# The attention loop of a two-layer block: splitting row maxima on GpSimd, copying them on ScalarE, and regrouping the value products

## The chip, the cores and the metric

One core of a Trainium2 chip runs the whole kernel. The metric is device time in microseconds (us) of one execution, the median over several runs. Engines are named as in the profile: PE is TensorE (PEld its weight loads), DVE is VectorE, ACT is ScalarE, POOL is GpSimd, SP is SyncE, which issues most transfers.

## The reference

The input is x of 2 sequences x 512 tokens x 128 features and one condition vector per sequence. A first layer (a gated linear recurrence and a gated MLP, with weights rounded to -1, 0, 1 and activations rounded to 8 bits) is followed by the layer that the change touches, causal attention with 16 heads of 8 features:

```python
qkv = (x @ Wqkv).reshape(b, t, 3, H, hd).transpose(2, 0, 3, 1, 4)
q, k, v = (qkv[0], qkv[1], qkv[2])
scores = jnp.einsum('bhqd,bhkd->bhqk', q, k) * hd ** (-0.5)
causal = jnp.tril(jnp.ones((t, t), bool))
scores = jnp.where(causal, scores, -jnp.inf)
attn = jax.nn.softmax(scores, axis=-1)
out = jnp.einsum('bhqk,bhkd->bhqd', attn, v)
out = out.transpose(0, 2, 1, 3).reshape(b, t, c)
return out @ Wproj + bproj
```

After it come the residual, a layer norm and an MLP with Gelu. Modulation by the condition vector stands around both halves.

## The kernel before

Everything is one program with an order written out by hand for each engine; engines meet at semaphores. There is no planner: each engine runs its own list in order, and waits on counters.

Attention works in 8 **groups** of four heads (`N_GROUPS`; two sequences, four groups each). Queries and keys are held as three bf16 parts each, stacked along the partitions of `QS` and `KS`: 48 rows for the products, and three more rows of `QS` for the negated row maxima, so that the second product gives score minus maximum directly. A group passes through these stages, spread over four steps of the loop over `n`:

1. **Scores for the maxima** (`score_item`, lines 1462 to 1464). Twelve items, 0 to 11, over four query tiles: 0 to 3 hold two heads each, 4 to 7 one head with 384 keys, 8 to 11 one head with 512 keys. They rotate through three PSUM banks together with the transposed maxima (`S_BANKS`, `NUMBER`): use k needs use k-3 read out.
2. **Row maxima** (`row_maxima`, line 1172, DVE): one reduction for each item.
3. **Split** (`split_maxima`, lines 1182 to 1186, DVE): a chain of four small instructions on 128x16, each of which waits for the one before, turns the group's maxima into three bf16 parts in `nmpart`.
4. **Transpose** (`maxima`, line 1474, PE), **copy** to SBUF (`copy_maxima`, line 1193, DVE, into `nmT`), and two transfers on SP's queue (line 354) into `QS`.
5. **Second scores and exponentials** (`exp_slot`): five slots (0 to 4) of two heads or tiles on PE (lines 1502, 1505, 1508), each followed by an exponential of 128x1024 on ACT (line 730) into `PT`.
6. **Values** (`values`, line 1522, PE): for each of four key tiles (0, 1, 3, 2 in this order) eight fp32 passes for four heads, which lie in four column groups of PE; all into PSUM bank 6.
7. **Value transposes**: ACT copies bank 6 to `pvs` (line 738), PE transposes it back into bank 6 (`values_rows`, line 1327), DVE divides (`divide`, lines 1201 and 1202). The next group's first values wait for the division (`attn_ready`), since they write the same bank.

In step n, PE's list is: scores of group n, item by item, with the transposes of maxima n-1 behind item 2, slot 3 of group n-2 behind item 1, value transposes of n-3 behind item 3, slot 4 of n-2 behind item 4, values of n-2 behind items 5, 6, 7 and 10, slots 0, 1, 2 of n-1 behind items 7, 9 and 11. DVE's list has the reductions, the copy of maxima n-1 behind item 2, the division n-3 behind item 3, and the split of n at the step's end. ACT's list has the copy to `pvs`, then slots 3 and 4 of n-2, then 0, 1, 2 of n-1. POOL has no work between about 164 us and 244 us. The order on PE is this:

```python
E_OLD = {1: 3, 4: 4}
E_NEW = {7: 0, 9: 1, 11: 2}
PV_AT = {5: 0, 6: 1, 7: 3, 10: 2}
PV_SLOTS = {0: 2, 1: 4, 3: 4, 2: 5}
```

Of the kernel before, what the change touches and what calls it, by code (L numbers as in the profile page):

```python
# [26 lines left out]
BF16 = mybir.dt.bfloat16  # L27
# [69 lines left out]
def _rotation():  # L97


    order = []  # L100
    for n in range(N_GROUPS + 1):
        for i in range(len(S_ITEMS)):
            if n < N_GROUPS:
                order.append((n, i))
            if i == 2 and n >= 1:
                order.append((n - 1, "maxima"))
    return {what: k for k, what in enumerate(order)}


NUMBER = _rotation()  # L110
S_BANKS = (4, 5, 7)

# [7 lines left out]
E_NEW = {7: 0, 9: 1, 11: 2}  # L120
PV_AT = {5: 0, 6: 1, 7: 3, 10: 2}
PV_SLOTS = {0: 2, 1: 4, 3: 4, 2: 5}
# [6 lines left out]
    "m_q", "m_q_act", "m_root", "m_ssq", "m_tr", "m_xq", "main_magic", "main_ready", "main_rounded", "masks_ready",  # L129
    "minv_ready", "mod_copied", "mod_pe", "mod_ready", "mx_ready", "niT_pe", "ni_ready", "nm_ready", "o_ready",  # L130
    "p_ready", "par_ready", "part0", "part1", "part2", "pr_pe", "prod_ready", "pv_pe", "pv_ready", "qk_pe",
# [7 lines left out]
def build(nc, x, cond_w, wa4, cond_rows, main_w, l1_w, bcast_rows, cols, rows1, consts, out):  # L139
    with ExitStack() as ctx:  # L140
# [188 lines left out]
        def _(sp):  # L329
# [20 lines left out]
            for n in range(B * NG):  # L350
                b, g = divmod(n, NG)
                sp.wait_ge(S["s_used"], NUMBER[n, "maxima"] + 1)
                for half in range(2):
                    sp.dma_start(QS[b][half * ROWS + SROWS:half * ROWS + XROWS, 2 * g:2 * g + 2, :],
                                 nmT[n % 2][half * 3 * HG // 2:(half + 1) * 3 * HG // 2, :]
                                 ).then_inc(nm_stacked[n % 2], 16)
                if n < 2:
                    stack_parts(sp, 1, 0, ((0,), (1, 2))[n])
# [8 lines left out]
        def _(pool):  # L367
# [93 lines left out]
            for b in range(B):  # L461
                nc.gpsimd.tensor_tensor(xs[:, tiles(b), :], xs[:, tiles(b), :], over_tiles(bproj_g[:, b, :]), ALU.add
                                        ).then_inc(S["biased"], 1)
            for b in range(B):
                pool.wait_ge(S["ln_var"], 3 * B + b + 1)
                root(rstd[:, tiles(b)], veps[:, tiles(b)]).then_inc(S["ln_root"], 1)

                pool.wait_ge(S["xhat_ready"], B + b + 1)
                nc.gpsimd.tensor_tensor(xs[:, tiles(b), :], xs[:, tiles(b), :], over_tiles(b2_g[:, b, :]), ALU.add
                                        ).then_inc(S["biased"], 1)  # L470
# [3 lines left out]
        def _(act):  # L474
# [250 lines left out]
            def exp_slot(n, s):  # L725
                if s == 0 and n >= 2:
# [4 lines left out]
                                     ).then_inc(S["p_ready"], 1)  # L731

            for n in range(N_GROUPS + 3):
                if n >= 3:
                    act.wait_ge(S["pv_pe"], n - 2)
                    if n >= 5:
                        act.wait_ge(S["at_pe"], n - 4)
                    nc.scalar.activation(pvs[(n - 3) % 2][:, :], bank(6), ACT.Copy).then_inc(S["pv_ready"], 1)
                for lag, slots in ((2, (3, 4)), (1, (0, 1, 2))):
                    if 0 <= n - lag < N_GROUPS:  # L740
                        for s in slots:
                            exp_slot(n - lag, s)
                            if n == N_GROUPS and s == 0:
                                columns_of_attention(0)
            modulate_columns(0, 1)
# [16 lines left out]
        def _(dve):  # L762
# [403 lines left out]
            def row_maxima(n, i):  # L1166

                qt, h0, nh = S_ITEMS[i]
                k = NUMBER[n, i]
                w = (qt + 1) * P  # L1170
                dve.wait_ge(S["s_pe"], k + 1)
                V.tensor_reduce(negmax[n % 2][:, qt, h0:h0 + nh],  # L1172
                                bank(S_BANKS[k % 3])[:, 0:nh * w].rearrange("p (h w) -> p h w", w=w),
                                AX.X, ALU.max, negate=True).then_inc(S["s_used"], 1)

            def split_maxima(n):

                nm = negmax[n % 2][:, :, :].rearrange("p t (a h) -> p t a h", a=2)
                left = nmrest[:, :, :].rearrange("p t (a h) -> p t a h", a=2)
                pt = nmpart[n % 2]  # L1180
                dve.wait_ge(S["s_used"], NUMBER[n, len(S_ITEMS) - 1] + 1)
                then(V.tensor_copy(pt[:, :, :, 0, :], nm))
                then(V.tensor_tensor(left, nm, pt[:, :, :, 0, :], ALU.subtract))
                then(V.tensor_copy(pt[:, :, :, 1, :], left))
                V.tensor_tensor(pt[:, :, :, 2, :], left, pt[:, :, :, 1, :], ALU.subtract
                                ).then_inc(S["nm_ready"], 1)

            def copy_maxima(n):
                k = NUMBER[n, "maxima"]
                dve.wait_ge(S["s_pe"], k + 1)  # L1190
                if n >= 2:
                    dve.wait_ge(nm_stacked[n % 2], 32 * (n // 2))
                V.tensor_copy(nmT[n % 2][:, :], bank(S_BANKS[k % 3])[0:3 * HG, 0:L // 2].bitcast(BF16)
                              ).then_inc(S["s_used"], 1)

# [18 lines left out]
            for n in range(N_GROUPS + 3):  # L1214
                for i in range(len(S_ITEMS)):
# [4 lines left out]
                    if n == 0 and i == 5:  # L1220
                        split_last(1)
                    if i == 2 and 1 <= n <= N_GROUPS:
                        copy_maxima(n - 1)
                    if i == 3 and n >= 3:
# [3 lines left out]
                if n == N_GROUPS + 1:  # L1228
                    ln_apply(list(range(NT)), 3 * B + 1, S["xhat_ready"])
                if n < N_GROUPS:  # L1230
                    split_maxima(n)
            add_attention(1)
# [11 lines left out]
        def _(pe):  # L1244
# [197 lines left out]
            project_rows(1)  # L1442

            def score_item(n, i):

# [3 lines left out]
                w = (qt + 1) * P  # L1449
                if k >= 3:  # L1450
                    pe.wait_ge(S["s_used"], k - 2)
                if i == 0 and n < PICKED:
# [14 lines left out]
            def maxima(n):  # L1467

                k = NUMBER[n, "maxima"]
                pe.wait_ge(S["s_used"], k - 2)  # L1470
                pe.wait_ge(S["nm_ready"], n + 1)
# [91 lines left out]
            for n in range(N_GROUPS + 3):  # L1563
                for i in range(len(S_ITEMS)):
# [8 lines left out]
                    if i == 2 and 1 <= n <= N_GROUPS:  # L1573
                        maxima(n - 1)
                    if i in E_OLD and 2 <= n <= N_GROUPS + 1:
                        exp_slot(n - 2, E_OLD[i])
                    if i in E_NEW and 1 <= n <= N_GROUPS:
                        exp_slot(n - 1, E_NEW[i])
                    if i == 3 and n >= 3:
                        values_rows(n - 3)  # L1580
                    if i in PV_AT and 2 <= n <= N_GROUPS + 1:
                        values(n - 2, PV_AT[i])
                    if n == N_GROUPS and i == 7:
                        pe.wait_ge(S["s_used"], NUMBER[N_GROUPS - 1, "maxima"] + 1)
                        columns_of_attention(0)
# [87 lines left out]
```

## Time and profile before

| what | before |
|---|---|
| runs | 270.01, 270.11, 271.88 us; median 270.11 us |
| profiled execution's own time | 272.03 us |
| its span, first to last instruction | 270.2 us |
| busy: PE, PEld | 163.4 us (60%), 101.4 us (38%) |
| busy: DVE, ACT, POOL | 190.4 us (70%), 144.2 us (53%), 77.4 us (29%) |
| chain that ended last, by engine | DVE 40%, PE 37%, POOL 6%, ACT 5%, issue 5%, DMA 4% |
| attention loop | from 153 us to about 249 us |
| mean granted TensorE clock | 0.842 of full speed |

The table is an average over the whole program, in which the first layer takes the first 137 us. For the change the middle of the attention loop matters, where one step follows another at equal spacing. The page's row of the granted clock shows full speed there; just before it, from about 169 to 179 us, the lower level stands (0.5 to 0.7 in slices of 6.75 us).

### The profile page before, as it was taken

To read this page: it belongs to the slowest core of one execution; us is meant where nothing else is said; L and a number is where in the kernel's file an instruction comes from. 1 tells how busy PE (TensorE), PEld (TensorE's weight loads), DVE (VectorE), ACT (ScalarE), POOL (GpSimd) and SP (SyncE) were. 2 spreads that over 40 slices of the span, in tenths; PEclk is the share of its full clock that TensorE was granted. 3 is DMA by queue.
4 is the path that set the end of the run, shared out by engine and by line. 5 is a ranking of instruction groups with operands and counts; after the bars stand their busy time and mean duration, and the time that the engine had idled before them with its cause. 6 is when DMAs were issued, how large, how long until landed. Compare 5 with 4: busy or idle time off the path is not lost.

```text
span 270.2 us, 4240 instructions
## 1 busy us (share of the span) xinstructions
PE 163.4 (60%) x1515; PEld 101.4 (38%) x1519; DVE 190.4 (70%) x530; ACT 144.2 (53%) x315; POOL 77.4 (29%) x90
## 2 busy tenths in 40 slices
PE   0222137907632400630846967898998998796985
PEld 0102034606521300300833524645545545453654
DVE  0688787899996798497588578759778878614411
ACT  3455769277796403594414542536545645775431
POOL 6243612235306334297015972000000000003110
PEclk9999999965575555595779977579999999999999
DMA  5995000000000000000000450321000000000011
GB/s 141 417 428 235 1 0 0 0 0 4 0 0 1 0 0 0 0 1 0 2 0 32 101 95 11 60 46 20 5 2 4 2 4 2 2 5 0 2 39 39
DMA packets 4491, 11.50 MB, mean 43 GB/s; under 512 B 1267, under 2 KB 2644, under 8 KB 3828
## 3 DMA queue, kind: packets, MB, share of 16 engines
q1 hardware_dynamic: 3510, 10.04, 11.1%
q0 software_dynamic: 960, 1.19, 2.1%
q8 instruction: 12, 0.20, 0.3%
q14 instruction: 9, 0.07, 0.1%
HBM read 8.24 MB, written 0.52 MB: 32 GB/s over the span
## 4 chain that ended last, share of the span: by engine, by line
DVE 40%; PE 37%; POOL 6%; ACT 5%; issue 5%; DMA 4%; SPq 1%; DVEq 0%
DVE negmax L1172 8%; PE ps L1522 6%; PE ps L1327 5%; PE ps L1462 4%; POOL uh L444 4%; PE ps L1552 3%; PE ps L1558 3%; DMA cw<-in_cond_w 2%; PE ps L1502 2%; DVE xhat L833 2%; DVE u L990 2%; PE ps L1409 2%; DVE mx L1073 2%; DVE bnst L820 2%; DMA QS<-nmT 1%
## 5 line engine op out<-in xcount | busy, mean ns | idle before, releaser
L1172 DVE TENSOR_REDUCE negmax<-ps 128x1 f32<-128x384 f32 (+3 forms) x96 | 52.9, 595 | 17.8 <-PE ps L1464 17.7
L730 ACT ACTIVATE PT<-ps 128x1024 f32<-128x1024 f32 x40 | 40.7, 1025 | 36.7 <-PE ps L1508 36.3
L377 POOL TENSOR_TENSOR rstd<-veps,mhalf 128x4 f32<-128x4 f32 x8 | 8.3, 1034 | 116.5 <-DVE veps L827 116.5
L1462 PE MATMUL ps<-KS,QS 48*128 48x384 bf16 (+3 forms) x128 | 33.9, 333 | 1.1 <-DVE negmax L1172 0.8
L1327 PE MATMUL ps<-k_f,u 128*128 128x128 f32 x40 | 10.0, 425 | 33.2 <-ACT u L642 23.4
L1502 PE MATMUL ps<-QS,KS 51*128 51x512 bf16 (+3 forms) x128 | 24.9, 319 | 0.9 <-DMA QS<-nmT 0.9
L1463 PE MATMUL ps<-k_b 64*128 64x128 bf16 x128 | 25.1, 234 | 0.0
L1522 PE MATMUL ps<-PT,V 128*9 128x512 f32 (+3 forms) x256 | 23.3, 448 | 1.9 <-ACT PT L730 1.2
L1464 PE MATMUL ps<-k_b 64*128 64x64 bf16 x128 | 22.2, 199 | 0.0
L1327 PEld LDWEIGHTS ps<-k_f,u 128*128 128x128 f32 x40 | 7.6, 220 | 35.2 <-DVE u L990 27.8
L1462 PEld LDWEIGHTS ps<-KS,QS 48*128 48x128 bf16 x128 | 11.1, 97 | 20.3 <-DVE negmax L1172 14.2
L1508 PE MATMUL ps<-k_b 64*128 64x128 bf16 x128 | 18.6, 225 | 0.0
L1505 PE MATMUL ps<-k_b 64*128 64x64 bf16 x128 | 17.8, 198 | 0.0
L377 POOL TENSOR_TENSOR rms<-vms,mhalf 128x4 f32<-128x4 f32 x10 | 10.2, 1032 | 21.0 <-DVE vms L964 20.8
L1464 PEld LDWEIGHTS ps<-k_b 64*128 64x128 bf16 x128 | 12.2, 105 | 5.5 <-issue 1.4
L323 POOL DMA_DIRECT2D KS<-part x24 | 13.4, 564 | 2.6 <-DVE part L1155 1.4
L1257 PE MATMUL ps<-k_f,cq 2*128 2x2 f32 x14 | 2.3, 248 | 18.9 <-DVE cq L853 18.9
L833 DVE TENSOR_SCALAR xhat<-xs,bnmv,rstd 128x128 f32<-128x128 f32 x32 | 10.8, 402 | 3.0 <-POOL rstd L377 2.9
L1386 PE MATMUL ps<-k_f,uh 128*128 128x128 f32 x32 | 5.9, 361 | 9.5 <-DVE uh L1125 9.5
L1463 PEld LDWEIGHTS ps<-k_b 64*128 64x128 bf16 x128 | 11.5, 101 | 0.0
L444 POOL TENSOR_TENSOR uh<-prod,brow 128x512 f32<-128x512 f32 x8 | 9.8, 1264 | 5.2 <-DVE prod L1112 5.2
L585 ACT ACTIVATE junk<-mx 128x128 f32<-128x128 f32 x16 | 4.7, 297 | 11.1 <-DVE mx L959 11.1
(207 smaller groups left out, 457.8 us busy)
## 6 DMA issues: line engine op xcount, KB each, us to landing
w<-in_wa SPq DMA_DIRECT2D x2, 1152.0 KB, 10.8
lw<-in_l_w SPq DMA_DIRECT2D x1, 1280.0 KB
brow<-in_bcast_rows SPq DMA_DIRECT2D x1, 1152.0 KB, 15.6
mw<-in_main_w SPq DMA_DIRECT2D x1, 1024.0 KB, 13.6
KS<-part POOLq DMA_DIRECT2D x12, 64.0 KB, 3.9
QS<-part SPq DMA_DIRECT2D x12, 64.0 KB
cw<-in_cond_w SPq DMA_DIRECT2D x1, 576.0 KB, 6.0
xs<-in_x SPq DMA_DIRECT2D x1, 512.0 KB, 7.6
```

The costliest lines, as they stand in the source:

```text
L377: return nc.gpsimd.tensor_tensor(r, v, mhalf[0:v.shape[0], 0:v.shape[-1]], ALU.pow)
L444: nc.gpsimd.tensor_tensor(uh[b][:, t, :], prod[b][t % 2][:, :], brow_of("nm2"), ALU.mult).then_inc(S["uh_raw"], 1)
L730: nc.scalar.activation(PT[n % 2][:, s, :], bank(2 * (use % 2), 2), ACT.Exp).then_inc(S["p_ready"], 1)
L1172: V.tensor_reduce(negmax[n % 2][:, qt, h0:h0 + nh], bank(S_BANKS[k % 3])[:, 0:nh * w].rearrange("p (h w) -> p h w", w=w), AX.X, ALU.max, n ...
L1327: ins = T.transpose(dst[:, tok(t)], src(t), ident)
L1462: T.matmul(dst, QS[b][rows, h, tok(qt)], KS[b][rows, h, 0:w], start=True, stop=False)
L1463: T.matmul(dst[:, w - P:w], k_of("pickLo", r), k_of("maskQlo", r), start=False, stop=False)
L1464: ins = T.matmul(dst[:, w - P // 2:w], k_of("pickHi", r), k_of("maskQhi", r), start=False, stop=True)
L1502: T.matmul(dsts[half], KS[b][rows, h, tok(kt)], QS[b][rows, h, kt * P:L], start=True, stop=False)
L1505: T.matmul(dsts[half][:, 0:P // 2], k_of("pickLo", r), k_of("maskKlo", r), start=False, stop=False)
L1508: ins = T.matmul(dsts[half][:, 0:P], k_of("pickHi", r), k_of("maskKhi", r), start=False, stop=True)
L1522: ins = T.matmul(bank(6)[32 * j:32 * j + HD + 1, kt * P:L], V1[b][:, kt, g * HG + j, :], src, start=(kt == 0), stop=(kt == 2))
```

## The change

It touches stages 3, 4, 6 and 7 only. The four split instructions move from DVE's list to POOL's, which gets a loop over the eight groups between its bias additions and its last square roots. The copy to `nmT` moves from DVE to ACT, between slots 3 and 4 of the older group. SP, and the PE uses behind the maxima's bank, wait for a new counter (`nm_copied`). The value transposes go from behind score item 3 to directly behind the maxima transposes, ahead of item 3. The value products go from four places to two: key tiles 0 and 1 behind item 5, tiles 3 and 2 behind slot 1 and item 9. DVE's place for the division (behind the reduction of item 3) stays.

```diff
-PV_AT = {5: 0, 6: 1, 7: 3, 10: 2}
+PV_AT = {5: (0, 1), 9: (3, 2)}
@@ sync
-                sp.wait_ge(S["s_used"], NUMBER[n, "maxima"] + 1)
+                sp.wait_ge(S["nm_copied"], n + 1)
@@ gpsimd
+            def split_maxima(n):
+
+                nm = negmax[n % 2][:, :, :].rearrange("p t (a h) -> p t a h", a=2)
+                left = nmrest[:, :, :].rearrange("p t (a h) -> p t a h", a=2)
+                pt = nmpart[n % 2]
+                pool.wait_ge(S["s_used"], len(S_ITEMS) * (n + 1))
+                nc.gpsimd.tensor_copy(pt[:, :, :, 0, :], nm).then_inc(S["nm_hi"], 1)
+                pool.wait_ge(S["nm_hi"], n + 1)
+                nc.gpsimd.tensor_tensor(left, nm, pt[:, :, :, 0, :], ALU.subtract).then_inc(S["nm_left"], 1)
+                pool.wait_ge(S["nm_left"], n + 1)
+                nc.gpsimd.tensor_copy(pt[:, :, :, 1, :], left).then_inc(S["nm_mid"], 1)
+                pool.wait_ge(S["nm_mid"], n + 1)
+                nc.gpsimd.tensor_tensor(pt[:, :, :, 2, :], left, pt[:, :, :, 1, :], ALU.subtract
+                                        ).then_inc(S["nm_ready"], 1)
+
+            for n in range(N_GROUPS):
+                split_maxima(n)
@@ scalar
+            def copy_maxima(n):
+                k = NUMBER[n, "maxima"]
+                act.wait_ge(S["s_pe"], k + 1)
+                if n >= 2:
+                    act.wait_ge(nm_stacked[n % 2], 32 * (n // 2))
+                nc.scalar.activation(nmT[n % 2][:, :], bank(S_BANKS[k % 3])[0:3 * HG, 0:L // 2].bitcast(BF16), ACT.Copy
+                                     ).then_inc(S["nm_copied"], 1)
+
...
-                for lag, slots in ((2, (3, 4)), (1, (0, 1, 2))):
-                    if 0 <= n - lag < N_GROUPS:
-                        for s in slots:
-                            exp_slot(n - lag, s)
-                            if n == N_GROUPS and s == 0:
-                                columns_of_attention(0)
+                if 2 <= n <= N_GROUPS + 1:
+                    exp_slot(n - 2, 3)
+                if 1 <= n <= N_GROUPS:
+                    copy_maxima(n - 1)
+                if 2 <= n <= N_GROUPS + 1:
+                    exp_slot(n - 2, 4)
+                if 1 <= n <= N_GROUPS:
+                    for s in range(3):
+                        exp_slot(n - 1, s)
+                        if n == N_GROUPS and s == 0:
+                            columns_of_attention(0)
@@ vector
+                if n >= 2 and i == 0:
+                    dve.wait_ge(S["nm_ready"], n - 1)
                 dve.wait_ge(S["s_pe"], k + 1)
...
-                    if i == 2 and 1 <= n <= N_GROUPS:
-                        copy_maxima(n - 1)
                     if i == 3 and n >= 3:
                         divide(n - 3)
...
-                if n < N_GROUPS:
-                    split_maxima(n)
@@ tensor
+            def bank_free(k):
+
+                if k >= 3 and USES[k - 3][1] == "maxima":
+                    pe.wait_ge(S["nm_copied"], USES[k - 3][0] + 1)
+                elif k >= 3:
+                    pe.wait_ge(S["s_used"], SCORES[k - 3])
+
...
                     if i == 2 and 1 <= n <= N_GROUPS:
                         maxima(n - 1)
+                    if i == 2 and n >= 3:
+                        values_rows(n - 3)
                     if i in E_OLD and 2 <= n <= N_GROUPS + 1:
                         exp_slot(n - 2, E_OLD[i])
                     if i in E_NEW and 1 <= n <= N_GROUPS:
                         exp_slot(n - 1, E_NEW[i])
-                    if i == 3 and n >= 3:
-                        values_rows(n - 3)
                     if i in PV_AT and 2 <= n <= N_GROUPS + 1:
-                        values(n - 2, PV_AT[i])
+                        for kt in PV_AT[i]:
+                            values(n - 2, kt)
                     if n == N_GROUPS and i == 7:
-                        pe.wait_ge(S["s_used"], NUMBER[N_GROUPS - 1, "maxima"] + 1)
+                        pe.wait_ge(S["nm_copied"], N_GROUPS)
                         columns_of_attention(0)
```

`USES` is the list of the rotation's uses in order, `SCORES[k]` how many of the first k+1 of them are score items, so that `s_used` now counts reductions alone.

## Rows read from the trace of the kernel before

**Rows 1.** Windows: busy us (instructions) of PE, PEld, DVE, ACT, POOL; clock, DMA.
```profile
191.92:201.66 9.74, 9.05 (x138) 5.06 (x136) 7.86 (x19) 5.68 (x7) 0.00 (x0) 1.00 0.01 4
```

**Rows 2.** Chain that ended last: start us, us, what.
```profile
185.90 0.39 PE ps L1474 x4
...
195.64 0.39 PE ps L1474 x4
...
201.66 2.50 DVE negmax L1172 x4
...
224.85 0.39 PE ps L1474 x4
...
234.35 0.40 PE ps L1474 x4
```

**Rows 3.** Timeline of PE, one step: start us, us, engine, line, tile.
```profile
195.64 0.39 PE L1474 MATMUL ps<-k_b,nmpart 128*12 128x128 bf16 x4 [0.60 <-DVE negmax L1172]
195.97 0.28 PE L1462 MATMUL ps<-KS,QS 48*128 48x256 bf16 x1
...
196.47 0.66 PE L1327 MATMUL ps<-k_f,pvs 128*128 128x128 f32 x4
197.06 0.33 PE L1462 MATMUL ps<-KS,QS 48*128 48x384 bf16 x1
...
198.06 1.05 PE L1522 MATMUL ps<-PT,V 128*9 128x512 f32 x8
...
199.39 0.83 PE L1522 MATMUL ps<-PT,V 128*9 128x384 f32 x8
...
201.15 0.40 PE L1462 MATMUL ps<-KS,QS 48*128 48x512 bf16 x2
...
201.47 0.39 PE L1502 MATMUL ps<-QS,KS 51*128 51x512 bf16 x2
```

**Rows 4.** Timeline of DVE, the same step.
```profile
196.76 0.67 DVE L1172 TENSOR_REDUCE negmax<-ps 128x2 f32<-128x512 f32 x1
197.36 0.23 DVE L1201 RECIPROCAL rden<-ps 128x16 f32<-128x16 f32 x1
197.62 0.29 DVE L1202 TENSOR_TENSOR attn<-ps,rden 128x128 f32<-128x128 f32 x1
197.83 1.01 DVE L1172 TENSOR_REDUCE negmax<-ps 128x1 f32<-128x384 f32 x2
```

**Rows 5.** Timeline of DVE and PE, first two groups.
```profile
164.65 0.18 DVE L1182 CAST nmpart<-negmax 128x16 bf16<-128x16 f32 x1
...
165.85 0.58 PE L1474 MATMUL ps<-k_b,nmpart 128*12 128x128 bf16 x4 [0.61 <-DVE negmax L1172]
...
175.13 0.59 PE L1474 MATMUL ps<-k_b,nmpart 128*12 128x128 bf16 x4
...
177.74 1.89 PE L1522 MATMUL ps<-PT,V 128*9 128x512 f32 x8
```

**Rows 6.** Timeline of DVE, ACT and PE, last maxima.
```profile
233.76 0.59 ACT L738 ACTIVATE pvs<-ps 128x512 f32<-128x512 f32 x1
...
234.77 0.41 DVE L1193 COPY nmT<-ps 12x512 bf16<-12x512 bf16 x1 [0.57 <-PE ps L1474]
...
236.09 1.69 PE L1522 MATMUL ps<-PT,V 128*9 128x512 f32 x16 [0.27 <-DVE attn L1202]
237.93 0.39 PE L1502 MATMUL ps<-QS,KS 51*128 51x512 bf16 x2 [0.15 <-DMA QS<-nmT]
```

**Rows 7.** Groups of POOL by form: busy us, mean ns of one, idle before.
```profile
L462 POOL TENSOR_TENSOR xs<-xs,bproj_g 128x512 f32<-128x512 f32 x2 | 2.5, 1271 | 0.0
...
L424 POOL TENSOR_TENSOR bproj_g<-brow,gates 128x128 f32<-128x128 f32 x2 | 0.9, 459 | 0.0
...
L369 POOL MEMSET mhalf<- 128x8 f32 x1 | 0.1, 101 | 0.0
```

**Rows 8.** Timeline of DVE and POOL around one root, early in the kernel.
```profile
15.10 0.14 DVE L843 TENSOR_SCALAR cs<-cs 2x1 f32<-2x1 f32 x1 [0.23 <-ACT junk L501]
...
15.32 0.55 POOL L377 TENSOR_TENSOR cs<-cs,mhalf 2x1 f32<-2x1 f32 x1 [6.53 <-DVE cs L843]
...
15.98 0.15 DVE L850 SCALAR_TENSOR_TENSOR cs<-cs 2x1 f32<-2x1 f32 x1 [0.55 <-POOL cs L377]
```

More of the change, by code:

```diff
@@ L106, in _rotation @@
                 order.append((n - 1, "maxima"))
-    return {what: k for k, what in enumerate(order)}
-NUMBER = _rotation()
+    return order
+USES = _rotation()
+NUMBER = {what: k for k, what in enumerate(USES)}
+SCORES = [sum(i != "maxima" for _, i in USES[:k + 1]) for k in range(len(USES))]
 S_BANKS = (4, 5, 7)
@@ L129 @@
     "m_q", "m_q_act", "m_root", "m_ssq", "m_tr", "m_xq", "main_magic", "main_ready", "main_rounded", "masks_ready",
-    "minv_ready", "mod_copied", "mod_pe", "mod_ready", "mx_ready", "niT_pe", "ni_ready", "nm_ready", "o_ready",
+    "minv_ready", "mod_copied", "mod_pe", "mod_ready", "mx_ready", "niT_pe", "ni_ready", "nm_copied", "nm_hi", "nm_left", "nm_mid", "nm_ready", "o_ready",
     "p_ready", "par_ready", "part0", "part1", "part2", "pr_pe", "prod_ready", "pv_pe", "pv_ready", "qk_pe",
@@ L1174, in row_maxima @@
                                 AX.X, ALU.max, negate=True).then_inc(S["s_used"], 1)
[L1176 to L1194, printed above, removed]
             def divide(n):
@@ L1449, in score_item @@
                 w = (qt + 1) * P
-                if k >= 3:
-                    pe.wait_ge(S["s_used"], k - 2)
+                bank_free(k)
                 if i == 0 and n < PICKED:
@@ L1469, in maxima @@
                 k = NUMBER[n, "maxima"]
-                pe.wait_ge(S["s_used"], k - 2)
+                bank_free(k)
                 pe.wait_ge(S["nm_ready"], n + 1)
```

## The prediction

> **What bounds the kernel now.** I first read the windows of one step of the attention loop: PE is busy 9.05 of 9.74 us, DVE 7.86, ACT 5.68, POOL not at all [rows 1]. So PE is nearly full, DVE has slack in the mean, and the question is where PE's missing 0.69 us go. The chain of waits gives the rhythm: the maxima transposes (L1474) start at 185.90, 195.64, ... 224.85, that is four steps of 9.74 us, and then 234.35, a step of 9.50 [rows 2]. I call the start of these transposes T and count from T = 195.64. In PE's timeline 0.60 us of idle time stand before them, put down to a DVE reduction [rows 3]. The chain says how: DVE reduces items 8 to 11 without a break from T+6.02 to T+8.52 [rows 2], does the four split instructions, and only then reduces item 0 of the next group, which the transposes' bank also waits for. From the end of reduction 11 to the next T there are 9.74 - 8.5 = 1.24 us. A step is thus "T to the end of reduction 11" (8.5) plus "maxima to transposes" (1.24), and PE could arrive 0.6 earlier.
>
> **The change, part by part.** Call L the time from the end of reduction 11 to the transposes under the change. The new step is R + L, with R the new time from T to the end of reduction 11, as long as PE comes no later.
>
> *R, by walking one step.* Transposes to the next instruction 0.33, score item 3 0.50, value transposes 0.59 [rows 3]. Now the value transposes come second: item 3 starts at 0.33 + 0.59 = 0.92 instead of 0.33. Before, its matmuls were long done when DVE came free for reduction 3 at T+1.12; now DVE waits for PE: item 3 ends about 0.57 after its start (1.49; a two-head item's own length plus mask products, an estimate from the 0.50 spacing), reduction 3 starts at 1.50, and reciprocal and product follow it at the same distances as before, which are 0.60 and 0.86 [rows 4], so the division ends at 1.50 + 0.86 + 0.29 = 2.65. Values of tile 0 started 0.15 after the division's end (198.06 against 197.91 [rows 3, 4]): now T+2.80 instead of T+2.42. Moving the transposes up without the division moving costs 0.38 here, though PE's work is the same.
>
> Tiles 0 and 1 then run as one burst. The rows show 1.05 and 0.83 apart [rows 3] and 1.69 for both together [rows 6], which is 0.19 less. The burst ends at 4.49. Items 6 and 7 follow as a pair in two row halves, as items 8 and 9 do now: 0.32 to the next instruction [rows 3]. From a pair's first start to the first reduction are 201.66 - 201.15 = 0.51 [rows 2, 3]. So reductions 6 and 7 run from about 4.92 to 5.93 (two at 0.51, [rows 4]). Slot 0, items 8 and 9 and slot 1 end near 5.9: 4.74 plus 0.32 for the pair and some 0.4 for each slot (201.47 and its length 0.39 [rows 3], estimate). Tiles 3 and 2 run in about 0.8, items 10 and 11 start near 6.65, and reduction 10 is due at 5.93 + 1.25 = 7.18: they are in time. So the four last reductions are unbroken, 2.50 [rows 2], and R = 5.93 + 2.50, about 8.4 against 8.5. The two bursts gain what the late division costs, and hardly more. DVE loses four instructions of 0.18 [rows 5] and a copy of 0.41 [rows 6]; these 1.1 us buy nothing in R, since DVE waits for PE at item 6.
>
> *L.* DVE to POOL is 0.08 (15.24 to 15.32), and from the end of a POOL instruction to a waiting DVE one 0.11 (15.87 to 15.98) [rows 8]; I take 0.11 for each of the three waits of POOL for itself (no row shows one; bounds: 0.04, as DVE's own waits, by the spacing 0.21 of 0.18-long instructions, and 0.3) and 0.14 from POOL to PE. That makes 0.55 + 4d, with d the length of a split instruction on POOL. No row has POOL at 128x16. The rows 128x128 (0.459) and 128x512 (1.271) lie on a line of 2.11 ns an element over 0.189 us [rows 7]; at 16 elements d = 0.223. Bounds: 0.10, the small memset, which reads nothing, and 0.459, eight times the elements [rows 7]. I take 0.223, since 16 elements are near the line's foot: L = 0.55 + 0.89 = 1.45.
> The Trainium skill (GPSIMD Engine Reference, section 3.1) speaks against the move: an elementwise tensor_tensor is 1.96 times slower on GpSimd than on the Vector engine, and GpSimd has two software dispatch hops where the other has one; by that figure d would be 0.35, L 1.93 and the kernel about 4 us slower. No run here shows it yet at this size.
>
> *Step by step.* First group: the first split begins at 164.65, T is 165.85 [rows 5], so L replaces 1.2. Second: T moves along. Third: step 2 runs at the lower clock level up to about the end of its first values (1.89 instead of 1.05 [rows 5]) and has no division to wait for; with the burst from 177.74 the pair 6, 7 starts near 180.2, reduction 11 ends near 184.2 instead of 184.66, and T = 185.90 comes at 184.2 + L: L - 1.7. Then four times (8.4 + L - 9.74) = 4 (L - 1.34), and the last 8.4 + L - 9.50 = L - 1.1. Sum: 7 L - 9.36. With L = 1.45 that is **+0.8 us**. The two ends of d give L = 0.95 and -2.7, L = 2.39 and +7.4.
>
> *The copy on ACT.* The nearest row is 0.59 for 128x512 from PSUM, against 0.41 on DVE [rows 6]. In steady steps it lies behind slot 3's exponential and ends near T+1.1; before, DVE delivered at T+1.19; item 5 asks for it only near T+2 and slot 0 for the transfers near T+4.7, which take 2.7 after the copy. Free, with 0.6 to spare. At the last group slot 0 does wait for the transfer (0.15 [rows 6]): +0.18 there, and -0.15 from tiles 3 and 2 in one burst. Together nothing. Behind the waiting copy stands slot 4's exponential, due later; SP's queue has nothing else by then. POOL's own list gets 8 waits, and its next root is due at 244, after the last split at 234.
>
> The sum stands against the span of 270.2, in an execution of 272.03 us; the median of the runs is 270.11. I add to the median: **270.9 us**.
>
> **Rivals.**
> (A) *POOL becomes the bound*, slower. Place: the four dependent instructions between reduction 11 and L1474. Every 0.1 in d costs 0.4 in L and 2.8 us in all. It decides (beyond 1%, 2.7 us) from L = 1.72, d = 0.29. For: strided 4-dimensional operands, bf16 results, a wait of POOL on itself at each step. Against: the line's foot. Halfway between the line and the 128x128 row, d = 0.34, L = 1.91: +4.0, **274.1 us**. The factor of the page named above lands at the same place.
> (B) *Really faster*: d near the memset's 0.10 and L at 0.95 gives -2.7, **267.4 us**; or DVE's freed 1.1 us let it work ahead so that R falls below 8.4. For: PE has 0.6 idle us to give back each step, six times. Against: four dependent instructions took 1.0 us on DVE already, and the division holds PE up.
> (C) *The clock.* The lower level stands from 169 to 179 us; if PE's changed gaps there lengthen it by a step, its fp32 values at 1.89 instead of 1.05 and the rest in proportion cost 2 to 4 us, **273 us**; a shorter one gives back as much less often.
> (D) *Nothing happens*: the split on POOL takes as on DVE, L near 1.3, total within 0.5 us. It lies inside the forecast.
>
> **How the numbers follow.** A measurement of this kernel tells about 1% (2.7 us) from no change. Forecast with (D), L from 1.0 to 1.7: 0.50, own range 268 to 273.4. (A) 0.31, (C) 0.06 on the slow side; (B) and a shorter low clock 0.13. So faster 0.13, same 0.50, slower 0.37. The range reaches down to (B)'s value, 267.3, and up to d = 0.42, that is L = 2.23 and +6.2, 276.3.
>
> **What would show it.** Right: 32 POOL instructions of about 0.22 us in `nmpart` and `nmrest`, T spaced at 9.85 us in the middle, idle time before L1474 put down to POOL's `nmpart` and near 0.8 us, a second idle time of some 0.4 before the first values put down to `attn`, values in pieces of 1.69 and about 0.85, DVE busy 6.7 us a step. Wrong: the division not waited for (then R is below 8.4), POOL instructions of 0.3 or more (rival A), T spaced at 9.1 (PE full, rival B), or a low clock beyond 180 us.

## The result, and the profile after

The changed kernel is slower by a little under 1%: 272.03 us (median of 20 runs, 270.47 to 273.67) against 269.75 us before (median of 20 runs, 268.48 to 271.88). The ratio is 1.0087, 95% interval 1.0071 to 1.0103: +2.3 us where +0.8 us was forecast.

The profiled executions are no fair pair for the total. That of before took 272.03 us, 2.3 above its median, and that of the changed kernel 273.67, 1.6 above its own. (Of one experiment, s_rows, the profiled execution was a slow one, with a granted clock of 0.5 to 0.6 through the whole attention loop, so its step is read from a second run of the kernel, s_rows_again.) So I compare steps. T is again the start of the maxima transposes, now L1490. The chain of waits of the changed kernel, with start, length, what:

```profile
184.30 0.38 PE ps L1490 x4
...
193.18 0.21 POOL nmpart L472
193.46 0.23 POOL nmrest L474
193.74 0.21 POOL nmpart L476
194.02 0.23 POOL nmpart L478
194.38 0.38 PE ps L1490 x4
...
224.60 0.38 PE ps L1490 x4
...
234.68 0.38 PE ps L1490 x4
```

These are four steps of 10.08 us and a last one of 10.08, where before had four of 9.74 and a last one of 9.50 [rows 2]. From the third T (184.30) to the eighth (234.68) that is 50.38 against 48.45 us, 1.93 more: 0.34 for each of the four, and 0.58 for the last. POOL's instructions take 0.20 and 0.22 us, 0.28 from start to start. One step in the windows view (columns as in [rows 1]):

```profile
194.38:204.46 10.08, 8.58 (x137) 5.16 (x138) 6.94 (x15) 6.09 (x8) 0.84 (x4) 1.00 0.01 3
```

DVE has lost 0.9 us of work a step and PE 0.5 us of busy time [rows 1], and the step is longer. Timeline of PE in the same step, answering to [rows 3] (the row marked PEld is a weight load):

```profile
194.38 0.38 PE L1490 MATMUL ps<-k_b,nmpart 128*12 128x128 bf16 x4 [0.65 <-POOL nmpart L478]
194.69 0.66 PE L1337 MATMUL ps<-k_f,pvs 128*128 128x128 f32 x4
195.28 0.28 PE L1478 MATMUL ps<-KS,QS 48*128 48x256 bf16 x1
...
197.21 1.69 PE L1538 MATMUL ps<-PT,V 128*9 128x512 f32 x16 [0.72 <-DVE attn L1216]
198.84 0.34 PE L1478 MATMUL ps<-KS,QS 48*128 48x384 bf16 x2
...
199.10 0.39 PE L1518 MATMUL ps<-QS,KS 51*128 51x512 bf16 x2
199.40 0.38 PE L1478 MATMUL ps<-KS,QS 48*128 48x512 bf16 x1
...
199.90 0.09 PEld L1478 LDWEIGHTS ps<-KS,QS 48*128 48x128 bf16 x1 [0.19 <-DVE negmax L1206]
199.91 0.39 PE L1478 MATMUL ps<-KS,QS 48*128 48x512 bf16 x1
...
200.62 0.84 PE L1538 MATMUL ps<-PT,V 128*9 128x128 f32 x16
201.39 0.40 PE L1478 MATMUL ps<-KS,QS 48*128 48x512 bf16 x2
```

Two stalls stand in brackets: 0.65 us for POOL's split, where before had 0.60 for DVE, and 0.72 us for the division, which is new. A third delay has no bracket in PE's own rows: items 8 and 9, which started as a pair before [rows 3], start at 199.40 and 199.91. The weight load of item 9 shows the reason: it waited for a DVE reduction, the one that frees item 9's bank. Timeline of DVE, answering to [rows 4]:

```profile
195.88 0.69 DVE L1206 TENSOR_REDUCE negmax<-ps 128x2 f32<-128x512 f32 x1 [1.42 <-PE ps L1480]
196.49 0.25 DVE L1215 RECIPROCAL rden<-ps 128x16 f32<-128x16 f32 x1
196.77 0.29 DVE L1216 TENSOR_TENSOR attn<-ps,rden 128x128 f32<-128x128 f32 x1
196.98 1.01 DVE L1206 TENSOR_REDUCE negmax<-ps 128x1 f32<-128x384 f32 x2
199.29 2.22 DVE L1206 TENSOR_REDUCE negmax<-ps 128x1 f32<-128x384 f32 x4 [1.30 <-PE ps L1480]
201.90 2.64 DVE L1206 TENSOR_REDUCE negmax<-ps 128x1 f32<-128x512 f32 x5 [0.39 <-PE ps L1480]
```

DVE waits 1.42 us for item 3 and does the division only behind it; it waits 0.39 us before reduction 10 (the row of 201.90), in the middle of the four that were unbroken [rows 2].

The rest of the difference lies at the end. In the windows behind the last T the granted clock falls, which it did not before:

```profile
236.00:238.00 2.00, 1.73 (x16) 0.37 (x15) 0.27 (x1) 1.02 (x1) 0.00 (x0) 0.64 0.02 6
238.00:240.00 2.00, 2.00 (x18) 0.44 (x10) 0.00 (x0) 0.00 (x0) 0.00 (x0) 0.51 0.00 0
240.00:242.00 2.00, 2.00 (x34) 1.08 (x30) 0.00 (x0) 1.74 (x3) 0.00 (x0) 1.00 0.00 0
```

A share of 0.5 is 1.2 GHz. The burst of tiles 0 and 1 of the last group then takes nearly twice as long, in PE's timeline:

```profile
236.42 3.09 PE L1538 MATMUL ps<-PT,V 128*9 128x512 f32 x16 [0.27 <-DVE attn L1216]
```

against 1.69 [rows 6]. From the last T to the final values (the 32 fp32 passes at 246.39, before at 244.75) it is 11.71 us against 10.40 (and 10.40 again in l_long, an experiment below with the changed kernel's order, whose clock did not fall there). So from the third T to the end of the span there are 87.6 us against 84.3: 1.9 from the steps, 1.3 from the part with this clock, and 0.1 behind it. What before loses in its own profile is in front of the third T: 10.77 us from the second to the third, with the low clock up to 179 us. s_rows_again, whose order up to there is that of before, takes 9.01 (175.10 to 184.11), and so does s_div (174.84 to 183.85). That is some 1.8 us which the profiled execution of before had and these two had not.

### The profile page after: what moved, and what is told of

The parts are those of the page before. It is cut to its first block, busy times and chain, and to the rows that moved or that the text cites. A ratio compares the mean times of both kernels' runs of the same rounds, so it can differ in the third digit from the quotient of the medians.

```text
span 271.9 us, 4246 instructions
## 1 busy us (share of the span) xinstructions
PE 158.9 (58%) x1515; PEld 100.5 (37%) x1519; DVE 182.7 (67%) x490; ACT 148.7 (55%) x323; POOL 83.8 (31%) x122
## 4 chain that ended last, share of the span: by engine, by line
PE 38%; DVE 36%; ACT 8%; POOL 8%; issue 5%; DMA 4%; SPq 1%; DVEq 0%; ACTq 0%
PE ps L1538 7%; DVE negmax L1206 6%; PE ps L1337 5%; PE ps L1478 4%; POOL uh L446 4%; PE ps L1568 3%; PE ps L1574 3%; DMA cw<-in_cond_w 2%; PE ps L1419 2%; PE ps L1428 2%; PE ps L1518 2%; DVE xhat L865 2%; DVE u L1022 2%; ACT PT L749 2%; DVE fg L1064 2%
## 5 line engine op out<-in xcount | busy, mean ns | idle before, releaser
L1478 PE MATMUL ps<-KS,QS 48*128 48x256 bf16 (+3 forms) x128 | 29.3, 320 | 1.8 <-DVE negmax L1206 0.6
L1538 PE MATMUL ps<-PT,V 128*9 128x512 f32 (+3 forms) x256 | 21.4, 457 | 4.9 <-DVE attn L1216 3.8
L1518 PE MATMUL ps<-QS,KS 51*128 51x512 bf16 (+3 forms) x128 | 22.2, 317 | 1.4 <-DMA QS<-nmT 1.4
L1479 PE MATMUL ps<-k_b 64*128 64x128 bf16 x128 | 22.1, 226 | 0.0
L472 POOL CAST nmpart<-negmax 128x16 bf16<-128x16 f32 x8 | 1.6, 198 | 60.9 <-DVE negmax L1206 60.9
L1480 PE MATMUL ps<-k_b 64*128 64x64 bf16 x128 | 19.6, 194 | 0.0
L1524 PE MATMUL ps<-k_b 64*128 64x128 bf16 x128 | 16.1, 221 | 0.0
L1478 PEld LDWEIGHTS ps<-KS,QS 48*128 48x128 bf16 x128 | 9.9, 95 | 14.6 <-DVE negmax L1206 7.5
L1521 PE MATMUL ps<-k_b 64*128 64x64 bf16 x128 | 15.1, 197 | 0.0
L1480 PEld LDWEIGHTS ps<-k_b 64*128 64x128 bf16 x128 | 10.8, 100 | 4.5 <-issue 0.7
L1396 PE MATMUL ps<-k_f,uh 128*128 128x128 f32 x32 | 5.3, 337 | 9.7 <-DVE uh L1157 9.7
```

The lines of the kernel that those rows point to most:

```text
L1478: T.matmul(dst, QS[b][rows, h, tok(qt)], KS[b][rows, h, 0:w], start=True, stop=False)
L1479: T.matmul(dst[:, w - P:w], k_of("pickLo", r), k_of("maskQlo", r), start=False, stop=False)
L1480: ins = T.matmul(dst[:, w - P // 2:w], k_of("pickHi", r), k_of("maskQhi", r), start=False, stop=True)
L1518: T.matmul(dsts[half], KS[b][rows, h, tok(kt)], QS[b][rows, h, kt * P:L], start=True, stop=False)
L1524: ins = T.matmul(dsts[half][:, 0:P], k_of("pickHi", r), k_of("maskKhi", r), start=False, stop=True)
L1538: ins = T.matmul(bank(6)[32 * j:32 * j + HD + 1, kt * P:L], V1[b][:, kt, g * HG + j, :], src, start=(kt == 0), stop=(kt == 2))
```

## The experiments

For each: the edit, what was expected (on record before the run), and the step, read as the spacing of the middle T's. "Changed" means the changed kernel.

### Undoing one part of the change

**u_div**: the division behind reduction 2.

```diff
-                    if i == 3 and n >= 3:
+                    if i == 2 and n >= 3:
                         divide(n - 3)
```

> The changed kernel with one thing altered: DVE does the division behind the reduction of item 2 instead of item 3. Theory (late division: with the value transposes ahead of item 3, DVE's reduction of item 3 and behind it the division wait for PE, and PE's first values wait for the division, 0.72 us of idle time a step): the first values start near T+2.4 instead of T+2.83, T to the end of reduction 11 falls from 8.80 to 8.4, the step from 10.08 to about 9.65 us, the whole kernel 2 us below the changed one, level with the kernel before. Rival (the split on POOL is the loss, the rest hides): the idle time before the values goes, but reduction 11 ends as late as now, the step stays at 10.08, no change of the total.

268.24 us, 0.9943 (0.9923 to 0.9964) of before; step **9.29**. PE's timeline:

```profile
201.07 0.38 PE L1490 MATMUL ps<-k_b,nmpart 128*12 128x128 bf16 x4 [0.64 <-POOL nmpart L478]
201.38 0.66 PE L1337 MATMUL ps<-k_f,pvs 128*128 128x128 f32 x4
...
203.11 1.69 PE L1538 MATMUL ps<-PT,V 128*9 128x512 f32 x16
...
210.36 0.38 PE L1490 MATMUL ps<-k_b,nmpart 128*12 128x128 bf16 x4 [0.65 <-POOL nmpart L478]
```

The values start at T+2.04 and wait for nothing; the step falls by 0.79, the whole shift of the values (2.83 to 2.04). I had expected 0.43, since I took PE to arrive at T+2.4 only. One line of order on DVE turns the loss into a gain: the late division is the cause of it, and with POOL's split unchanged the rival falls.

**u_pv**: the value products at their old four places.

```diff
-PV_AT = {5: (0, 1), 9: (3, 2)}
+PV_AT = {5: (0,), 6: (1,), 7: (3,), 10: (2,)}
```

> The changed kernel with the value products at their four old places (tiles 0, 1, 3, 2 behind items 5, 6, slot 0, 10). Late-division theory: the burst of tiles 0 and 1 costs nothing, only its late start does; the old places start as late, lose the 0.2 us that merging saves, and the step is 10.1 to 10.2 us. Rival (the bursts starve DVE: item 9 waits for reduction 6, item 10 stands behind the second burst and DVE idles 0.39 us before reduction 10): the last four reductions are unbroken again, T to the end of reduction 11 falls by about 0.4 and the step to 9.7.

273.63 us, 1.0151 (1.0116 to 1.0186); step **10.19**. So the bursts gain 0.11 a step here; they don't harm, and they gain little. The total is 1.6 us above that of the changed kernel, where the steps give 0.56; the rest is not explained by this profile (its execution was the fastest of the four).

**u_rows**: the value transposes back behind item 3.

```diff
-                    if i == 2 and n >= 3:
-                        values_rows(n - 3)
...
+                    if i == 3 and n >= 3:
+                        values_rows(n - 3)
```

> The changed kernel with the value transposes back behind item 3. Late-division theory: reduction 3 starts near T+0.95, the division follows the transposes at once and ends near T+2.1, the values start when PE gets there, near T+2.4, step about 9.65 us, total 2 us below the changed kernel, as u_div. Rival (POOL's split is the loss): step 10.08. If u_rows and u_div differ, the transposes' place costs more than the division's wait.

269.53 us, 0.9977 (0.9954 to 1.0001); step **9.49**, 0.59 less than the changed kernel. The values start at T+2.25.

**u_split**: the split back on DVE.

```diff
@@ vector
-                if n >= 2 and i == 0:
-                    dve.wait_ge(S["nm_ready"], n - 1)
...
+            def split_maxima(n):
...
+                dve.wait_ge(S["s_used"], len(S_ITEMS) * (n + 1))
+                then(V.tensor_copy(pt[:, :, :, 0, :], nm))
+                then(V.tensor_tensor(left, nm, pt[:, :, :, 0, :], ALU.subtract))
+                then(V.tensor_copy(pt[:, :, :, 1, :], left))
+                V.tensor_tensor(pt[:, :, :, 2, :], left, pt[:, :, :, 1, :], ALU.subtract
+                                ).then_inc(S["nm_ready"], 1)
...
+                if n < N_GROUPS:
+                    split_maxima(n)
@@ gpsimd
...
-            for n in range(N_GROUPS):
-                split_maxima(n)
```

> The changed kernel with the four split instructions back on DVE, at the end of its step as before (copy on ACT, transposes and bursts as changed). The changed kernel has 1.28 us from the end of reduction 11 to the maxima transposes, the kernel before 1.24, since there the transposes' bank waits for reduction 0 behind the split. Late-division theory: 1.24 again, step 10.0 to 10.1, no change. Rival (POOL's split is the loss): the step falls by 0.3 to about 9.74 and the total by 2 us.

271.86 us, 1.0075 (1.0052 to 1.0098); step **10.05**. POOL against DVE is 0.03 a step. The last step is another matter: 9.80 here, 10.08 in the changed kernel. With the split on DVE the last step was shorter before as well (9.50 against 9.74); with it on POOL it is not. So the move to POOL costs some 0.1 us in the four middle steps and 0.3 in the last.

**u_copy**: the copy to `nmT` back on DVE.

```diff
@@ vector
+            def copy_maxima(n):
...
+                V.tensor_copy(nmT[n % 2][:, :], bank(S_BANKS[k % 3])[0:3 * HG, 0:L // 2].bitcast(BF16)
+                              ).then_inc(S["nm_copied"], 1)
...
+                    if i == 2 and 1 <= n <= N_GROUPS:
+                        copy_maxima(n - 1)
                     if i == 3 and n >= 3:
@@ scalar
             def copy_maxima(n):
...
-                nc.scalar.activation(nmT[n % 2][:, :], bank(S_BANKS[k % 3])[0:3 * HG, 0:L // 2].bitcast(BF16), ACT.Copy
-                                     ).then_inc(S["nm_copied"], 1)
+                pass
```

> The changed kernel with the copy of the transposed maxima back on DVE, between reduction 2 and reduction 3. It ends 0.2 us earlier after the transposes than ScalarE's; item 5 and slot 0, which wait for it, come 1 us and more later. Late-division theory: DVE waits for item 3 anyway while it copies, step 10.08, total within 0.5 us of the changed kernel. Rival (moving the copy is part of the loss or gain): step off by more than 0.1.

272.56 us, 1.0093 (1.0060 to 1.0125); step **10.07**. The copy's engine makes no difference.

**u_pv10**: the second burst one item later.

```diff
-PV_AT = {5: (0, 1), 9: (3, 2)}
+PV_AT = {5: (0, 1), 10: (3, 2)}
```

> The changed kernel with the second burst (tiles 3 and 2) one item later, behind item 10 instead of item 9. Theory for the term that my walk missed (item 9 waits for the bank of reduction 6, slot 1 and the burst follow late, and DVE idles 0.39 us before reduction 10): reductions 8 to 11 are unbroken again, T to the end of reduction 11 is 8.4 instead of 8.8 us, the step 9.7, the total 2 us below the changed kernel. Rival (DVE is fed by PE's total work, so the place of the burst does not matter): 10.08, or item 11 becomes late in place of item 10.

269.55 us, 1.0003 (0.9982 to 1.0025); step **9.64**. DVE's timeline:

```profile
204.63 0.69 DVE L1206 TENSOR_REDUCE negmax<-ps 128x2 f32<-128x512 f32 x1 [1.42 <-PE ps L1480]
...
205.72 1.01 DVE L1206 TENSOR_REDUCE negmax<-ps 128x1 f32<-128x384 f32 x2
208.04 3.46 DVE L1206 TENSOR_REDUCE negmax<-ps 128x1 f32<-128x384 f32 x6 [1.30 <-PE ps L1480]
```

The six reductions 6 to 11 are one row of 3.46 us now, without the 0.39. The late division is still there (1.42), so the two losses are separate: this one costs 0.44 a step. Items 8 and 9 still start 0.51 apart in this trace (198.51 and 199.02); what has changed is that item 10 no longer stands behind the burst.

### One part alone, on the kernel before

**s_rows** and **s_rows_again**: the value transposes ahead of item 3.

```diff
                         maxima(n - 1)
+                    if i == 2 and n >= 3:
+                        values_rows(n - 3)
...
-                    if i == 3 and n >= 3:
-                        values_rows(n - 3)
```

> The kernel before with one part of the change alone: the value transposes directly behind the maxima transposes, ahead of item 3. Late-division theory: reduction 3 waits for PE, the division ends near T+2.65, the first values start at T+2.8 instead of T+2.42, and since everything up to reduction 11 hangs on it the step is 10.1 instead of 9.74 us, the total 2 us above the kernel before. Rival (the move is harmless by itself, the wait comes from the burst or from the split on POOL): step 9.74.

> The same kernel as s_rows, for a profile at the full clock: step 10.1 (10.12 from the late-division walk: 9.74 + 0.38), first values at T+2.8, idle time before them put down to the division. Rival: a step of 9.9 or less, the rest of the total from elsewhere.

Timed: 271.91 us, 1.0064 (1.0042 to 1.0086). The step comes from s_rows_again: **10.15**, in PE's timeline:

```profile
204.42 0.39 PE L1474 MATMUL ps<-k_b,nmpart 128*12 128x128 bf16 x4 [0.61 <-DVE negmax L1172]
204.74 0.66 PE L1327 MATMUL ps<-k_f,pvs 128*128 128x128 f32 x4
207.26 1.04 PE L1522 MATMUL ps<-PT,V 128*9 128x512 f32 x8 [0.72 <-DVE attn L1202]
```

The values start at T+2.84 with the same 0.72 us of waiting. This one move costs +0.41 a step, more than the whole change.

**s_pv**: the two bursts.

```diff
-PV_AT = {5: 0, 6: 1, 7: 3, 10: 2}
+PV_AT = {5: (0, 1), 9: (3, 2)}
...
-                        values(n - 2, PV_AT[i])
+                        for kt in PV_AT[i]:
+                            values(n - 2, kt)
```

> The kernel before with the two bursts of value products alone. In the run with the transposes back behind item 3, first values to the end of reduction 11 took 5.96 us with the bursts; here 2.42 + 5.96 + 1.24 gives a step of 9.62, so the bursts alone gain 0.1 a step, at most 1 us in all. Rival (the bursts harm by starving DVE): 9.9 or more.

269.20 us, 0.9994 (0.9964 to 1.0023); step **9.64**, 0.10 less than before. DVE's timeline has the same 0.39 us ahead of reduction 10, though the division is not late here:

```profile
200.42 1.29 DVE L1172 TENSOR_REDUCE negmax<-ps 128x1 f32<-128x512 f32 x2 [0.39 <-PE ps L1464]
```

So that wait belongs to the bursts and not to the late division.

**s_div**: as s_rows, with the division behind reduction 2.

```diff
@@ vector
-                    if i == 3 and n >= 3:
+                    if i == 2 and n >= 3:
                         divide(n - 3)
@@ tensor
                         maxima(n - 1)
+                    if i == 2 and n >= 3:
+                        values_rows(n - 3)
...
-                    if i == 3 and n >= 3:
-                        values_rows(n - 3)
```

> The kernel before with the value transposes ahead of item 3, as in s_rows, and DVE's division behind reduction 2 instead of 3: split and copy on DVE and four places of values as before. If the division's place is what makes the move of the transposes a loss, the move is now a gain: division ends near T+1.9 (the copy to nmT stands ahead of it), values near T+2.1 instead of T+2.42, step 9.4 against 9.74 of before and about 10.1 of s_rows. Rival (the transposes ahead of item 3 starve DVE by themselves): 9.74 or more.

267.76 us, 0.9913 (0.9885 to 0.9942); step **9.36**. Moving the transposes is a gain of 0.38 as soon as the division moves with them. No engine had to be relieved for it.

For a middle step the parts add up: 9.74 + 0.41 (transposes) - 0.10 (bursts), both measured on the kernel before, + 0.03 (split on POOL) + 0.01 (copy on ACT), both measured on the changed one, = 10.09; measured 10.08.

### The price of L, and the engine of the split again

**l_long**: the third split instruction twice.

```diff
-                nc.gpsimd.tensor_copy(pt[:, :, :, 1, :], left).then_inc(S["nm_mid"], 1)
-                pool.wait_ge(S["nm_mid"], n + 1)
+                for again in range(2):
+                    nc.gpsimd.tensor_copy(pt[:, :, :, 1, :], left).then_inc(S["nm_mid"], 1)
+                    pool.wait_ge(S["nm_mid"], 2 * n + again + 1)
```

> The changed kernel with the third split instruction on POOL done twice, one after the other (same result). One instruction with its wait takes 0.28 us there. If the step is R + L, L goes from 1.28 to 1.56, the step from 10.08 to 10.36, and the total rises by 7 times 0.28, 1.9 us, to about 274. Rival (PE could not come sooner anyway): no change.

Step **10.34**, +0.26 for a POOL chain that is 0.26 longer; PE's wait before the transposes grows from 0.65 to 0.92:

```profile
195.96 0.38 PE L1491 MATMUL ps<-k_b,nmpart 128*12 128x128 bf16 x4 [0.91 <-POOL nmpart L479]
206.30 0.38 PE L1491 MATMUL ps<-k_b,nmpart 128*12 128x128 bf16 x4 [0.92 <-POOL nmpart L479]
```

So a step is R + L, one for one. The total is 274.88 us, 1.0157 (1.0100 to 1.0214), 2 us more than the changed kernel by the ratios, as seven times 0.26 would have it; the interval is wide.

**c_div_split**: u_div and u_split together.

```diff
@@ vector
-                    if i == 3 and n >= 3:
+                    if i == 2 and n >= 3:
                         divide(n - 3)
...
+                if n < N_GROUPS:
+                    split_maxima(n)
@@ gpsimd
...
-            for n in range(N_GROUPS):
-                split_maxima(n)
```

> The changed kernel with the division behind reduction 2 and the split back on DVE, so the difference to u_div (step 9.29, total 268.2) is the split's engine alone. As in u_split against the changed kernel, L is 1.25 on DVE against 1.28 on POOL: step 9.25 to 9.3, same total within 0.5 us. Rival (with the division early, DVE's 0.85 us of split delay its next reductions and then the division): 9.6 or more, and only then is the move to POOL worth anything.

267.50 us, 0.9897 (0.9846 to 0.9948); step **9.26** against 9.29 with POOL. The split's engine makes next to no difference in a middle step here either; the last step is 9.02 against 9.29.

### Repairs

**v_rows_first**: u_div, and the value transposes ahead of the maxima transposes.

```diff
@@ vector
-                    if i == 3 and n >= 3:
+                    if i == 2 and n >= 3:
                         divide(n - 3)
@@ tensor
+                    if i == 2 and n >= 3:
+                        values_rows(n - 3)
                     if i == 2 and 1 <= n <= N_GROUPS:
                         maxima(n - 1)
-                    if i == 2 and n >= 3:
-                        values_rows(n - 3)
```

> The changed kernel with the division behind reduction 2 and the value transposes ahead of the maxima transposes, in the 0.65 us in which PE waits for the split. If POOL's chain of 1.28 us sets T whatever PE does, the 0.59 us of the value transposes vanish behind it: values near T+1.5, step 8.7 us against 9.29, total 5 to 6 us below the changed kernel. Rival (PE is full, its work only moves): step stays at 9.2 to 9.3 as with the early division alone. Second rival: the copy to pvs on ScalarE, which ends 0.6 us ahead of T, comes late and holds the transposes; then part of it, 9.0.

264.31 us, 0.9798 (0.9768 to 0.9829) of before; step **8.71**. The gap before the transposes is filled, in PE's timeline:

```profile
207.98 0.65 PE L1337 MATMUL ps<-k_f,pvs 128*128 128x128 f32 x4
208.57 0.39 PE L1490 MATMUL ps<-k_b,nmpart 128*12 128x128 bf16 x4
210.03 1.37 PE L1538 MATMUL ps<-PT,V 128*9 128x512 f32 x12
```

**v_best1**: v_rows_first with the second burst behind item 10.

```diff
-PV_AT = {5: (0, 1), 9: (3, 2)}
+PV_AT = {5: (0, 1), 10: (3, 2)}
```

> Division behind reduction 2, value transposes ahead of the maxima transposes, and the second burst behind item 10: the three repairs together on the changed kernel. Single steps measured 8.71 for the first two. If DVE's 0.36 us of idle time ahead of reduction 10 still bound, 8.35; but PE has hardly any idle time left at 8.71, so I expect 8.6 to 8.7 and a total 6 us below the kernel before, no better than without the third repair.

266.10 us, 0.9853 (0.9827 to 0.9879); step **8.86**, worse than without and above the 8.6 to 8.7 that I expected. DVE's gap had ceased to bind: v_rows_first still has 0.35 us of it, but its chain of waits doesn't pass through DVE. The chain now runs over ScalarE and a transfer; in v_best1:

```profile
200.79 0.60 ACT pvs L765
201.40 0.05 issue
201.44 0.65 PE ps L1337 x4
202.09 0.33 PE ps L1490 x4
202.45 0.59 ACT nmT L757
203.06 0.69 SPq L356
203.76 0.04 issue
203.80 1.88 DMA QS<-nmT
205.68 0.05 issue
205.73 0.39 PE ps L1518 x2
```

This is a loop of its own: slot 2's exponential, copy to `pvs`, value transposes, maxima transposes, copy, two transfers, slot 0. The later burst lengthens it, since slot 2's exponential starts 3.00 us behind slot 0 instead of 2.87.

**v_best2** and **v_slot_first**: u_div with slot 4 of the older group, instead of the value transposes, in the gap; second burst behind item 10 (v_best2, whose diff this is) and behind item 9 (v_slot_first, without the line of `PV_AT`).

```diff
-PV_AT = {5: (0, 1), 9: (3, 2)}
+PV_AT = {5: (0, 1), 10: (3, 2)}
-E_OLD = {1: 3, 4: 4}
+E_OLD = {1: 3}
...
+                    if i == 2 and 2 <= n <= N_GROUPS + 1:
+                        exp_slot(n - 2, 4)
                     if i == 2 and 1 <= n <= N_GROUPS:
                         maxima(n - 1)
```

> As v_best1, but the gap ahead of the maxima transposes is filled with slot 4 instead of the value transposes, which stay behind them. Slot 4 is longer than the gap (0.9 against 0.65), so T comes 0.2 later than the split allows, but the exponential of slot 4 starts sooner. PE-bound reading: 8.6 to 8.7 again, since only the order of the same work differs. Rival: ScalarE runs slot 4's exponential before slot 3's is out, PE waits for a bank pair, and the step is 9 or more.

> v_best2 with the second burst back behind item 9. If slot 4 in the gap is what gains, and the burst's place is indifferent or slightly harmful as between v_rows_first (8.71) and v_best1 (8.86), the step is 8.4 to 8.6. If the later burst was needed here, 8.9, since DVE idles 0.36 before reduction 10 again.

v_best2: 264.01 us, 0.9780 (0.9746 to 0.9815), step **8.56**. v_slot_first: 266.64 us, 0.9870 (0.9807 to 0.9934), step **8.98**: here DVE's gap of 0.39 before reduction 10 is back and lies on the chain, so my lower expectation missed and its alternative came. v_best2 and v_rows_first beat both kernels, by 2% of before and by 3% of the changed one; their intervals overlap.

## Why the prediction was right and where it failed

**Right: what sets a step.** "T to the end of reduction 11" plus "maxima to transposes", R + L, held in every run in which PE waits for the split ahead of the transposes, and l_long shows it one for one. It does not set the step in v_rows_first, v_best1 and v_best2, where the loop over the transfers does.

**Right: the late division.** Values at T+2.80 were forecast, T+2.83 measured; s_rows against s_div, and the changed kernel against u_div, show it as the cause. That the transposes' move costs 0.38 by itself was near (0.41 in s_rows_again).

**L was too long, and this hid the other error.** 1.45 was forecast; the last reduction ends near 193.10 and T is 194.38, which makes 1.28. The instructions were right (0.223 forecast, 0.20 and 0.22 measured); the waits of POOL for itself were 0.07, not 0.11. The kernel before has 1.24 with its split on DVE. The Trainium skill's factor of 1.96 for elementwise work on GpSimd (GPSIMD Engine Reference, section 3.1) does not hold at 16 elements: a tensor_tensor took 0.22 us on POOL against 0.18 on DVE, where by my line the fixed part is nearly all. (By my own formula the d of 0.35 gives an L of 1.95, not 1.93.) Rival (A) fell, and with it most of my slow side. But L stands in the sum seven times: with 1.28 in place of 1.45 it gives -0.4 us and not +0.8. That the kernel came out slower, as forecast, is thus luck in part: an L that was too long stood in for an R that was too short.

**Failed: the step of the sum that says "R = 5.93 + 2.50, about 8.4".** R is 8.80 (194.38 to about 193.10 + 10.08). The 5.93 held: reductions 6 and 7 start at T+4.91 (4.92 forecast). What failed is "So the four last reductions are unbroken, 2.50": reduction 10 starts at T+7.52 where 7.18 was forecast, behind 0.39 us of waiting. So the fault is in the bursts: for "The two bursts gain what the late division costs" they had to gain nearly 0.5 a step, and they gain 0.10 (s_pv) and 0.11 (u_pv). I started items 8 and 9 as a pair, as the row of before has them, and did not carry the three banks through: item 9 uses the bank of item 6, and reduction 6 itself comes late behind the burst (item 6 starts at T+4.46). So item 9 starts 0.51 behind item 8, the second burst follows at T+6.24 instead of 5.9, items 10 and 11 at T+7.01 instead of 6.65, and DVE waits. I had found items 10 and 11 "in time" with next to nothing to spare (6.65 + 0.51 = 7.16 against 7.18), from a start that was 0.36 too early. u_pv10 takes the second burst out of the way of item 10, and R falls by 0.44; s_pv has the wait of 0.39 without the late division.

**What this makes of the sum.** From the third T to the eighth my terms with L = 1.28 give 4 (8.4 + 1.28 - 9.74) + (8.4 + 1.28 - 9.50), about -0.1 us. The missing 0.4 in R, five times, are +2.0; together +1.9, and 1.93 were measured. The terms in front of the third T can't be tested so well. The term "L - 1.7" was walked from the profile of before, whose low clock went on to 179 us. The third T came at 184.30 where 184.2 + 1.45 was forecast, but u_div, whose order up to there is the same, has it at 182.49; in the order of before it lies at 183.85 (s_div), 184.11 (s_rows_again) and 185.90. With a spread of nearly 2 us within one order, single profiles can't say what the change does to this stretch, and that stays open.

**Also missed: how much room the division left.** I had PE arrive at the values near T+2.4, with "some 0.4" of waiting; u_div shows 2.04, and the wait was 0.72. In the forecast of the changed kernel this made no error, since DVE's division was the later of the two.

**The clock.** Rival (C) looked for it at 169 to 179 us; there the changed kernel's low clock ended sooner than in the profile of before: its first burst, at 177.06, already took the short 1.69 us. It fell at the end instead, from about 236.5 to 240 us, and cost 1.3 us in that profile. Of the other profiles u_div, u_rows, u_split, u_copy and u_pv10 show it (the burst behind the last T at 2.99 to 3.18 us); before, s_pv, s_div, s_rows_again, u_pv, l_long, c_div_split and the four repairs don't (1.69). PE was idle 1.15 us ahead of the last T in before and 1.2 to 1.8 in those that fell, but l_long was idle 2.06 us and kept its clock, so idle time there is not enough to tell. How often a plain run has it, and so how much of the 2.3 us is the clock's, stays open: steps 1.9 and clock 1.3 are together more than 2.3.

**The copy on ACT** was costed at nothing, and u_copy agrees. The forecast of +0.8 us had the direction right and was a third of the 2.3 that were measured; the direction is owed in part to the two errors that cancelled.

## What to carry to other kernels

When work on a full engine is moved earlier, look at who delivers its consumer: the value transposes came 0.5 us earlier in the step, but the division stood in DVE's list behind a reduction that the same move had made late. In a walk through a steady step, carry every rotating buffer through to the end of the chain; a pair that starts together before may not do so when the step ahead of it is bunched. And an idle gap at a fixed wait (here 0.65 us ahead of the transposes) can be worth more as a place for other work (0.58 a step, v_rows_first against u_div) than a change of the engine that causes the wait (0.03).

## What the runs showed of the hardware

- Small elementwise instructions on POOL (128x16, strided, bf16 or fp32 out) took 0.20 to 0.22 us and started some 0.07 behind one another's end; on DVE it was 0.18 and 0.03.
- A ScalarE copy from PSUM took 0.59 us for 12 partitions x 512 bf16 as for 128 partitions x 512 fp32; DVE's copy of the first took 0.41.
- The transfers of `nmT` landed 2.6 us after the copy in v_best1 (a piece of 0.69 us on SP's queue, then 1.88 us until the data were there). In the two quickest orders, v_rows_first and v_best2, the chain of waits runs over these transfers and not over DVE's reductions; in v_best2 it passes slot 4's exponential in place of the transposes.
